# Warm-up products around the exchanges of maxima, six exponential banks in the drain, late context products in the first apply batch, cross shifts six steps behind

**Trace summary.** The page is one execution under the profiler, slowest core; times in us unless marked ns, Lnnn a source line. Parts: engine busy times, 40 slices in busy tenths (PEclk is TensorE's granted clock), DMA queues, the critical chain, the costliest instruction groups (busy, mean ns, idle before and its releaser), DMA issues. The chain is left out here.

```text
span 930.3 us, 15181 instructions; the slowest of 8 cores (922.1 to 930.3 us)
## 1 busy us (share of the span) xinstructions
PE 802.0 (86%) x5486; PEld 466.6 (50%) x5486; DVE 499.7 (54%) x974; ACT 443.2 (48%) x949; POOL 196.2 (21%) x392
## 2 busy tenths in 40 slices
PE   4998999989998898997788868989888899679886
PEld 3554653333343344443544435666656566456663
DVE  3667468888535778675677723125444314341621
ACT  0221238888857577661266661205717120580450
POOL 1003246566230010010666410010010001001000
PEclk9999979999986799999699977999999998688997
DMA  8200000000000000000700002020042314000000
GB/s 236 74 1 1 0 1 2 1 2 2 2 1 1 1 1 2 1 2 0 248 2 2 1 1 100 12 90 1 1 143 107 108 43 133 27 1 1 0 2 14
DMA packets 10136, 31.78 MB, mean 34 GB/s; under 512 B 2768, under 2 KB 6384, under 8 KB 9296
## 3 DMA queue, kind: packets, MB, share of 16 engines
q1 hardware_dynamic: 9776, 29.34, 10.3%
q10 hardware_dynamic: 288, 1.48, 0.6%
HBM read 30.48 MB, written 0.33 MB: 33 GB/s over the span
## 5 line engine op out<-in xcount | busy, mean ns | idle before, releaser
L1710 DVE TENSOR_REDUCE max_all<-units 128x4 f32<-128x1024 f32 (+1 forms) x120 | 144.0, 1201 | 41.1 <-PE units L1542 20.4
L1681 ACT ACTIVATE l0s_statistics_E<-units,scalars 128x512 f32<-128x512 f32 x160 | 105.4, 688 | 21.8 <-PE units L1567 20.7
L1997 ACT ACTIVATE l0s_apply_E<-units,scalars 128x1024 f32<-128x1024 f32 x80 | 87.4, 1117 | 31.1 <-PE units L1891 31.1
L2079 DVE TENSOR_SCALAR l0s_apply_E_int<-l0s_apply_E 128x1024 bf16<-128x1024 f32 x80 | 54.9, 687 | 30.5 <-ACT l0s_apply_E L1997 29.4
L1567 PE MATMUL units<-l0s_statistics_shifted,arena 32*128 32x256 bf16 x320 | 60.3, 271 | 9.0 <-ACT l0s_statistics_E L1681 8.9
L1681 ACT ACTIVATE l0c_statistics_E<-units,scalars 120x512 f32<-120x512 f32 x80 | 50.6, 684 | 24.8 <-PE units L1564 24.8
L1185 PE MATMUL units<-l0s_wqkv_sb,project_turned 128*128 128x320 f32 x192 | 58.8, 450 | 1.5 <-DVE project_turned L1032 1.5
L169 PE MATMUL units<-ident_sb 128*128 128x128 f32 x242 | 36.5, 311 | 19.8 <-DMA ident_sb<-in_ident 11.1
L1580 PE MATMUL units<-l0s_statistics_E,l0s_statistics_ones 128*32 128x256 f32 x640 | 50.9, 391 | 0.1
L1185 PEld LDWEIGHTS units<-l0s_wqkv_sb,project_turned 128*128 128x128 f32 x192 | 35.5, 195 | 20.7 <-issue 9.7
L169 PEld LDWEIGHTS units<-ident_sb 128*128 128x128 f32 x242 | 33.9, 222 | 22.7 <-issue 11.7
(11 more groups left out here) (387 smaller groups left out, 1598.8 us busy)
## 6 DMA issues: line engine op xcount, KB each, us to landing
arena<-in_l0f_w SPq DMA_DIRECT2D x1, 3840.0 KB, 15.7
weights<-in_l1f_w SPq DMA_DIRECT2D x1, 3840.0 KB, 15.6
x_sb<-in_x SPq DMA_DIRECT2D x1, 1920.0 KB, 18.0
arena<-in_l0f_w SPq DMA_DIRECT2D x1, 1600.0 KB, 19.0
weights<-in_l1f_w SPq DMA_DIRECT2D x1, 1600.0 KB, 18.6
arena<-in_l_wo SPq DMA_DIRECT2D x1, 1600.0 KB, 10.0
l0s_wqkv_sb<-in_l0s_wqkv ACTq DMA_DIRECT2D x1, 1440.0 KB, 9.6
weights<-in_l1s_wo SPq DMA_DIRECT2D x1, 800.0 KB, 7.0
```

The costliest lines, as they stand in the source:

```text
L1681: nc.scalar.activation(E[0:key_parts, m % E_UNITS, 0:cols], exp_bank(m)[0:key_parts, 0:cols], ACT.Exp, scale=S[0:key_parts, SCORE:SCORE + ...
L1710: nc.vector.tensor_reduce(G.max_all[:, i * HALVES:(i + 1) * HALVES, AT_ONCE * p:AT_ONCE * (p + 1)] .rearrange("p t h -> p h t"), scores_of ...
L1997: nc.scalar.activation(E[0:kk, n % BUFFERS], unit(n)[0:kk, :, 0:KT * N], ACT.Exp, scale=S[0:kk, SCORE:SCORE + 1]).then_inc(exp_ready.sem, 1)
L2079: nc.vector.tensor_scalar(E_int[0:kk, n % BUFFERS].rearrange("p a n -> p (a n)"), E[0:kk, n % BUFFERS].rearrange("p a n -> p (a n)"), MAGI ...
```

**Old kernel.**

| What | Value |
|---|---|
| time, median of 3 runs | 932.93 us (932.46 to 933.56) |
| the profiled execution's own time, and its span | 932.08 us, 930.3 us |
| spans of the 8 cores | 922.1 to 930.3 us |
| busy share: TensorE, VectorE, ScalarE, GpSimd | 86%, 54%, 48%, 21% |
| project | 0 to 108.9 us |
| l0s statistics | 108.9 to 269.9 us |
| l0s apply | 269.9 to 441.6 us |
| l0c statistics | 441.6 to 548.6 us |
| l0c apply | 548.6 to 571.6 us |
| rest of the network | 571.6 us to the end |

**Task.**

```python
def fq_sym(x, bits=8):            # symmetric; fq_zero is the same with 255 levels and no sign
    qmax = 2.0 ** (bits - 1) - 1.0
    delta = jnp.maximum(jnp.max(jnp.abs(x)), 1e-08) / qmax
    q = jnp.clip(jnp.round(x / delta), -qmax - 1.0, qmax) * delta
    return x + jax.lax.stop_gradient(q - x)

def attention(x, ctx, Wq, Wk, Wv, Wo, bo, heads):     # B, N, C = 8, 256, 320; heads = 20; M = 120 keys of ctx
    q = fq_sym(x @ Wq); k = fq_sym(ctx @ Wk); v = fq_sym(ctx @ Wv)
    # ... split into heads of 16
    scores = jnp.einsum('bhnd,bhmd->bhnm', q, k) * dh ** (-0.5)
    w = fq_zero(jax.nn.softmax(scores, axis=-1))
    out = jnp.einsum('bhnm,bhmd->bhnd', w, v)
    return out @ Wo + bo

h = attention(layer_norm(x), layer_norm(x), ...)      # self: stages l0s
x = x + h
h = attention(layer_norm(x), ctx, ...)                # cross: stages l0c
x = x + h
# feed-forward, then the blocks L1, L2 and L3, one batch to a core
```

**Patch.**

- The exchanges get products with the identity between turn and share, after the share, and in some places ahead of the turn; the first turns of the statistics are followed by four. WARM_CROSS goes from 12 to 5.
- The exponentials of the last steps of a statistics stage, where the scores' four banks are no longer written, rotate over six banks.
- ScalarE does a dummy Ln at the end of a statistics stage.
- In l0c statistics the lag is 6 and the turns stand at places 1, 2, 3.
- In l0s apply two of six late context products stand ahead of the first batch, four inside it in free bank uses. Free uses and steps without one get two or three identity products. The context maxima are taken batch by batch. GpSimd starts on the shifts of batches 1 to 7 only when VectorE has finished those of batch 0.

```diff
+    def tensor_turn_and_share(self, pe, columns, warm_bank):
+        self.tensor_turn(pe, columns)
+        self.P.warm_bank(pe, warm_bank, WARM_FOUND)
+        self.tensor_share(pe)
+        self.P.warm_bank(pe, warm_bank, WARM_SHARED)
...
-WARM_CROSS = 12
-WARM_FOUND, WARM_SHARED, WARM_FILL, WARM_DRAIN = 4, 6, 3, 2
+WARM_CROSS = 5
+WARM_FOUND, WARM_SHARED, WARM_FIRST_TURNS, WARM_FILL, WARM_DRAIN = 3, 5, 4, 3, 2
+WARM_REDUCED, WARM_MISSING, WARM_LATENT = 7, 3, 2
...
+        def exp_bank(m):
+            late = m - FIRST_LATE
+            bank = 4 + m % 2 if late < 0 else late % 6 if late % 6 < 4 else 4 + (FIRST_LATE + late % 6) % 2
+            return G.psum[:, bank * 512:(bank + 1) * 512]
...
-            TOGETHER, LAG = 2, 5
+            TOGETHER, LAG = 2, 6
...
-            shift_tiles, shift_places, turn_places = [(0, 1, 2), (3, 4)], [4, 6], [2, 3, 5]
+            shift_tiles, shift_places, turn_places = [(0, 1, 2), (3, 4)], [4, 6], [1, 2, 3]
...
+                P.warm_bank(pe, 0, WARM_FIRST_TURNS)
                 for n in range(TOTAL):
...
-                    if own_kv and STEPS <= n <= last_step:
-                        pe.wait_ge(max_ready, STEPS)
-                        P.warm_bank(pe, 0, WARM_DRAIN)
+                    if last_turn < n <= last_step:
+                        pe.wait_ge(turn_read, turn_of)
+                        P.warm_bank(pe, 7, WARM_DRAIN)
+                pe.wait_ge(exp_ready, B * U)
+                P.warm_bank(pe, 0, WARM_FOUND)
                 pe.wait_ge(step, 2)
                 shared.tensor_turn(pe, S[:, WMAX:WMAX + 1])
+                P.warm_bank(pe, 0, WARM_FOUND)
...
                 shared.tensor_share(pe)
+                P.warm_bank(pe, 0, WARM_SHARED)
...
                 copy(summed_rows[:, :], sum_bank).then_inc(sums_read, 1)
+                nc.scalar.activation(scratch[:, :], G.ident[0:1, 0:1], ACT.Ln)
...
-CTX_MAX_STEPS = (4, 14)
+CTX_MAX_STEPS = (0, 3)
+START_LATE = 2
...
+                    elif own_kv and i == 0 and kind in ("out", "Q"):
+                        contexts_at[p] = START_LATE + len(contexts_at)
...
-                    g.wait_ge(split, 1)
+                    g.wait_ge(*shifts_ready.at(0, 1))
...
                     if (i, kind, c) not in use:
+                        if i < 0 and (kind, c) != ("xT", 1):
+                            warm(WARM_MISSING)
                         return
...
                 if own_kv:
-                    contexts(0, 4)
+                    for n in range(START_LATE):
+                        context(n, G.psum[:, 2048 + n * 512:2560 + n * 512]).then_inc(context_ready, 1)
+                else:
+                    P.warm_bank(pe, 0, WARM_SHARED)
...
+                    if p not in USES and i == 0:
+                        warm(WARM_LATENT)
...
                 if own_kv:
+                    for t in range(HALVES):
+                        banks.wait_read(pe, use[batches - 1, "Q", t])
+                    P.warm_bank(pe, 6, WARM_REDUCED)
                     pe.wait_ge(*maxima_ready.at(0, 1))
```

More of the change, by code:

```diff
@@ L1199, in _ @@
                 pe.wait_ge(*maxima_ready.at(0, 1))
-                shared.tensor_turn(pe, S[:, AMAX:AMAX + 3])
                 pe.wait_ge(made.sem, 3)
                 pe.wait_ge(*copied.at(B - 1, len(PROJECTED)))
-                P.warm_bank(pe, 4, WARM_FOUND)
-                shared.tensor_share(pe)
-                P.warm_bank(pe, 4, WARM_SHARED)
+                shared.tensor_turn_and_share(pe, S[:, AMAX:AMAX + 3], 4)
             @block.scalar
@@ L1304, in statistics_phase, with wait_exp_bank @@
         blocks = lambda i: G.ctx_blocks[:, 1 + (i - 1) % 3 if i else 0]
-        exp_bank = lambda m: G.psum[:, 2048 + m % 2 * 512:2048 + (m % 2 + 1) * 512]
+        def exp_bank(m):
+            late = m - FIRST_LATE
+            bank = 4 + m % 2 if late < 0 else late % 6 if late % 6 < 4 else 4 + (FIRST_LATE + late % 6) % 2
+            return G.psum[:, bank * 512:(bank + 1) * 512]
+        def wait_exp_bank(pe, m):
+            late = m - FIRST_LATE
+            if late < 0:
+                before = m - 2
+            elif late < 4:
+                pe.wait_ge(max_ready, STEPS)
+                return
+            else:
+                before = m - 6 if late >= 6 else FIRST_LATE + late - 6
+            if before >= 0:
+                pe.wait_ge(exp_ready, before + 1)
         GROUP = B // 2
@@ L1322, in statistics_phase @@
         summed_rows = P.sb("summed_rows", [128, 2 * N])
+        scratch = P.sb("scratch", [1, 1])
         shared = SharedMaxima(P, 1, 4, 5)
@@ L1343, in statistics_phase @@
         last_step = max(units_at)
+        FIRST_LATE = min(i * U + u for n in units_at if n > STEPS for i, u in units_at[n])
+        last_turn = max(i * SPAN + p for i in range(B) for p in shift_places)
         sums_at = {}
@@ L1555, in wait_unit @@
                         pe.wait_ge(turn_read, number_of(i, "shifted", h // PER_TILE) + 1)
-                    m = i * U + u
-                    if m >= 2:
-                        pe.wait_ge(exp_ready, m - 1)
+                    wait_exp_bank(pe, i * U + u)
                 def unit(i, u, n):
@@ L1776, in apply_phase @@
         batch_of = lambda i, kind, c: i - LAG.get((kind, c), 1)
-        use, m = {(0, "q", 0): 0}, 1
+        use, m, contexts_at = {(0, "q", 0): 0}, 1, {}
         for i in range(batches + 2):
@@ L1782, in apply_phase @@
                         use[batch_of(i, kind, c), kind, c] = m
+                        m += 1
+                    elif own_kv and i == 0 and kind in ("out", "Q"):
+                        contexts_at[p] = START_LATE + len(contexts_at)
+                        use["context", contexts_at[p]] = m
                         m += 1
@@ L1802, in apply_phase @@
         if own_kv:
-            ctx_max_ready = P.event("ctx_max_ready", 2)
+            ctx_max_ready = P.event("ctx_max_ready", 1)
+            ctx_reduced = P.event("ctx_reduced", 2 * B)
+            ctx_maxima = P.sb("ctx_maxima", [M, 2, B])
             norm = TurnedNorm(P, G.qw["l0c_gb"], 1)
@@ L1817, in _ @@
                 nc.gpsimd.memset(V[:, :, :, :], 0.0).then_inc(set_up.sem, 1)
-                nc.gpsimd.memset(oT[:, :, :], 0.0).then_inc(set_up.sem, 1)
                 def values(i):
@@ L1828, in _ @@
                 values(0)
+                nc.gpsimd.memset(oT[:, :, :], 0.0).then_inc(set_up.sem, 1)
                 if own_kv:
                     rest = logs[:, FIRST:]
-                    g.wait_ge(split, 1)
+                    g.wait_ge(*shifts_ready.at(0, 1))
                     for n in range(SHIFTS):
@@ L1849, in _, with warm, context @@
             def _(pe):
+                issued = [0]
+                def warm(products):
+                    banks.wait_free(pe, issued[0])
+                    for _ in range(products):
+                        nc.tensor.matmul(banks[issued[0]][:, 0:128], G.ident[:, :], G.ident[:, :], start=True, stop=True)
+                def context(n, bank):
+                    c = 2 * B - LATE_CONTEXT + n
+                    return project_context(nc, G, bank, c // 2, c % 2)
                 def bank_use(i, kind, c):
                     if (i, kind, c) not in use:
+                        if i < 0 and (kind, c) != ("xT", 1):
+                            warm(WARM_MISSING)
                         return
                     m = use[i, kind, c]
+                    issued[0] = m + 1
                     banks.wait_free(pe, m)
@@ L1883, in scores @@
                         pe.wait_ge(exp_ready.sem, n - 1)
-                    elif own_kv:
-                        pe.wait_ge(context_read, 2 * (n + 1))
                     for k, kk in enumerate(key_tiles):
@@ L1903, in weights_times_v @@
                     if own_kv and n == 0:
-                        pe.wait_ge(context_read, LATE_CONTEXT)
+                        pe.wait_ge(context_read, START_LATE)
                     slots = [head_rows_at(2 * p + a) for a in range(2)]
@@ L1925, in weights_times_v @@
                     last.then_inc(pv_done.sem, 1)
[L1927 to L1930, removed]
                 if own_kv:
-                    contexts(0, 4)
+                    for n in range(START_LATE):
+                        context(n, G.psum[:, 2048 + n * 512:2560 + n * 512]).then_inc(context_ready, 1)
+                else:
+                    P.warm_bank(pe, 0, WARM_SHARED)
                 pe.wait_ge(*shifts_ready.at(0, 1))
-                pe.wait_ge(*set_up.at(0, 2))
                 bank_use(0, "q", 0)
-                if own_kv:
-                    contexts(4, LATE_CONTEXT)
                 for n in range(batches * PAIRS):
@@ L1944, in _ @@
                     for kind, c in USES.get(p, []):
-                        bank_use(batch_of(i, kind, c), kind, c)
+                        if i == 0 and p in contexts_at:
+                            m = use["context", contexts_at[p]]
+                            issued[0] = m + 1
```

(40 more changed lines are left out.)

**Effect.** The kernel now needs 1.1% less time.

The changed kernel takes 924.07 us, median of 4 executions (921.98 to 924.46); the kernel before took 932.93 us beside it. The ratio is 0.9892, 95% interval 0.9875 to 0.9909. By the medians that is 8.9 us less, by the interval 8.5 to 11.7 us: about half of the 20 us that were forecast, and 0.07 us outside the forecast range.

What follows compares the result with a forecast made beforehand. Where the change acts, TensorE, often at its lower clock, or a chain of small steps on several engines sets the end. Terms 6 + 3 + 2.5 + 1 - 2 + 2 + 3 + 2 + 5 - 2.5 = 20 us off 932.9: 913 us, range 902 to 924.

Steps and rivals of the forecast that it cites:

- the apply start: First two batches of the l0s apply stage: 5 us off if added identity products hold TensorE's upper clock, chance about 0.6.
- The place of the context products: Start of l0s apply: two instead of four ahead of the first query turn save 1 us; four in the first batch cost ScalarE 2 us.
- The statistics start: Start of the first statistics stage: 3 us off if added identity products hold TensorE's upper clock, chance about 0.6.
- the shifts' chain on VectorE: Start of l0s apply: VectorE's casts run without GpSimd's copies beside them, about 3 us off.
- The early table load: Ln table load moved into the idle end of both statistics stages: 1.3 us each, counted as 2.5 us.
- The second table load: Ln table load moved into the idle end of the cross statistics stage, 1.3 us off.
- The cross statistics: First turns of l0c statistics: five warm products instead of twelve, which held the turns up, 3 us off.
- steady part: Cross statistics: a sixth step of lag hides most of TensorE's 8.3 us wait for the shifts' copy, 5 us off.
- The cross apply's output: Cross apply's 12 output products, which took 5.95 us: 2 us off if the upper clock holds, chance about 0.6.
- The drain of l0s statistics: Drain of the statistics: six banks and fewer warm products give 2 us.
- The smaller context maxima: Context maxima: the two long ones become small ones, 2 us off.
- products ahead of turns and shares: Three exchanges: warm products stand ahead of the turn or the share, costing 2.5 us in all.

Runs made afterwards that it cites:

- run 14: Not a follow-up run: in "had to run 14 us of added products", run is a verb and 14 us a duration.

**Why the prediction was wrong.**

The main cause of the measured outcome: of twelve stretches of the slowest core ten took 21.1 us less in all, and two gave 13.0 back, 1.9 in the cross apply and 11.1 at one place, the start of the l0s apply stage. There TensorE fell to 1.2 GHz on all eight cores and then had to run 14 us of added products at that clock. The forecast had expected the opposite there.

**The step that failed** was the apply start: 5 us saved on the first two batches if the clock held, at a chance of 0.6, and the four context products in the first batch priced at 2 us of ScalarE. Both looked at the wrong side. The changed kernel leaves TensorE idle for 1.99 and 0.69 us just ahead of the first batch, because only two context products stand where four had stood; identity products were added to the exchange before and to the free bank uses behind, but none to this gap. The granted clock was 1.00 up to 268 us and 0.50 for the next 30. A context product then takes 2.49 us instead of 1.34, four of them and three groups of fillers come to 14 us, and the time from the first exponential to the first output rows went from 19.9 to 31.0 us. The kernel before was at 0.50 there too, from 285 to 300 us, but without these products: it is the work put in at half clock that cost the time.

With nine identity products put into those gaps, one and the same program had 19.2 us there on the six cores that kept the clock and 31.2 us on the two that lost it, in a third wait of 1.59 us. With five more products in that third place, all eight kept it (19.8 to 20.4 us), and two executions took 912.8 and 914.4 us. The long wait would have come up on one of these eight cores alone, so the third place is tested by that one.

That these lie near the forecast 913 us is luck and does not bear the sum out. The sum counted 6 us for a clock that holds with a chance of 0.6; with the clock held its own terms give 10 us, and so 909 us. And what the held clock did here was to make the added products harmless: the time to the first output rows, 19.8 to 20.4 us, is no shorter than the 19.9 us of the kernel before.

The Trainium skill, "TensorE: Matmul & The Clock Gate", section "What's actually happening", says that the half-rate clock is the default and that recent activity of TensorE releases it. For the fall the traces agree: it came with 2.7 us of waits. For the return they show more than that: the level stayed at 0.50 for about 30 us, although TensorE was busy almost throughout. Why it stayed is open.

**The place of the context products.** Priced on ScalarE alone, they looked cheap. Put back ahead of the first batch, with everything else changed, the kernel took 914.09 us, 10.0 less, although the clock fell there too, only later. Work moved into a stretch is to be priced on every engine at the clock that the stretch may get. The fillers in that batch, meant to hold a clock that was already lost, cost 2.5 us: without them it took 28.2 to 29.1 us to the first output rows, and 920.38 us in all.

**The statistics start** (3 us forecast, at a chance of 0.6): 5.6 us on the slowest core. In the kernel before, six of eight cores already kept 1.00 there and two fell (0.73 and 0.79), and the slowest core sets the time. With the four identity products behind the first turns taken out again the kernel took 928.05 us, and in its profiled execution three of six cores fell (two more were late before that stage and are not counted). On a core that keeps its clock they gain little (23.9 to 23.4 us); their use is that no core of eight falls.

**The other terms.** The start of l0s apply lost 4.5 us (10.65 to 6.15 us), forecast 5.3. By the timeline the shifts' chain on VectorE gave 2.0 of it (5.15 to 3.16 us from its first cast to its last), where 3 were forecast: the last cast ran undisturbed, the first did not. The early table load gave 1.3, and two context products less the rest, 1.2; with four ahead again it was 1.2 to 1.5 us longer. The second table load was counted at 1.3 us too, but the start of cross apply gave 0.5 us on the slowest core, and on the others it took 8.9 us before and 8.8 to 9.3 after.

The cross statistics gave 3.3 us at the start (18.6 to 15.3 us), forecast 3. In their steady part the forecast was 5 us: TensorE's 8.3 us of waits for the shifts ahead of the second scores did vanish, but it now waits 4.6 us for them ahead of its turns, VectorE waits 7.9 us for these turns in place of 3.7, and the stretch lost 2.6 us. With the lag of five put back it was 2.1 us longer, on all cores, and the kernel's time the same.

The cross apply's output was 2.6 us quicker at full clock, forecast 2, but its exponentials 1.9 us slower. The sum had no term for that: identity products now stand in their free steps and bank uses, and the clock was below full on all eight cores (0.79 to 0.85). Over the cores of all runs the exponentials took 9.0 us where the clock was 1.00, and 9.9 to 10.9 us at 0.78 to 0.87, against 8.2 us before, at 0.50. The drain of l0s statistics gave 1.8 us, forecast 2. The smaller context maxima (2 us) and the products ahead of turns and shares (2.5 us against) were not measured apart from the rest.

**What to carry to other kernels.**

In this kernel warm-up products had to cover every wait of TensorE up to the dense stretch, not only the exchange: list the waits in the timeline ahead of it and fill each, longest first, and do not put more work behind an uncovered one. Look at all cores: where a clock falls on some cores only, the slowest one sets the time. So a change that helps two cores of eight can be worth its full size, and one that leaves a core to chance gives its gain only in the executions in which no core falls (911.75 us in one, 919.18 in another of the same program). A wait taken from one engine inside a ring of engines can come up at another: count what the ring's second-longest member leaves.

**What the runs showed of the hardware.**

- A difference of 0.01 us in who starts first went with 12 us. In the run with nine products put into the gaps, GpSimd's cast and VectorE's rounding started within 0.01 us of each other on all cores, and the one ahead took its shorter time (GpSimd 1.41 us, VectorE 0.69 us), the one behind a longer one (GpSimd 1.96 us, VectorE 1.95 us). Where the starts differ by less than 0.005 us, their order in the trace does not tell which takes longer. The Trainium skill, "GPSIMD Engine Reference", section "1. Specifications", says that GpSimd shares its SBUF interfaces with VectorE, and that there is contention with VectorE's instructions in a two-port mode or with two SBUF inputs; the trace agrees that they hinder each other, with 1.95 against 0.69 us for the same rounding.
- Once at half clock, TensorE stayed there for 30 us while busy. Core 5 of the changed kernel:

```profile
268.70:299.30 30.60, 30.60 (x141) 12.97 (x139) 12.30 (x21) 17.56 (x21) 6.26 (x5) 0.50 0.00 1
```
